# One program per engine for both halves of a linear-attention and ternary feed-forward layer, with the first feed-forward block prepared inside the first half

## What was changed

All engines get one program that holds both halves, in one block, and the PSUM banks and SBUF of the two halves lie over each other at fixed offsets, guarded by semaphores instead of the end of the first block. The first two sub-blocks of `xmid` are loaded into `xb` ahead of the last ternary unit's store. The squares, folds and statistics of feed-forward block 0 stand in sub-block 14 (`last2`), its centring, scaling and operand sums at the start of sub-block 15, ahead of that sub-block's residual addition. The first seven weight units are loaded in sub-block 15. The absolute sums move from sub-blocks 0 to 6 (five in each) to sub-blocks 1 to 5 (seven or six in each), the threshold from the end of sub-block 6 to that of 5, and with it every ternary unit one sub-block earlier. The first weight units are loaded only when `wos` is there. The steady loop of the second half is not changed, but for bank names. In the diff below indentation alone is not shown as a change.

```diff
-ABS_PER_SUB = 5
+ABS_OF_SUB = {1: (0, 7), 2: (7, 14), 3: (14, 20), 4: (20, 26), 5: (26, 32)}
 TERN_PER_SUB = 4
-THETA_SUB = 6
+THETA_SUB = 5
...
 def abs_units(i):
-    return range(min(i * ABS_PER_SUB, NUNIT), min((i + 1) * ABS_PER_SUB, NUNIT))
+    return range(*ABS_OF_SUB.get(i, (0, 0)))
...
+        ps = lambda n: stk.enter_context(nc.psum_tensor(n, [128, SUB], F32))
+        pb = [ps(f"pb{j}") for j in range(4)]
+        pv = [ps(f"pv{j}") for j in range(2)]
+        psm = ps("psm")
+        stsq = ps("stsq")
+        fa = [psm, pv[1]]
+        fb = pv[0]
+        fc = stsq
+        ga = [pb[0], pb[1]]
+        gb = pb[2]
+        gc = pb[3]
...
+        sb("arena", [128, 205 * 256], F32)
+        at = lambda n, s, d, o: nc.alloc_sbuf_tensor_at(n, s, d, offset=base + o)
...
+        def sync(e):
...
+            for i in range(nsub):
+                if i == 0:
                     e.wait_ge(s_amm, 16)
+                    e.wait_ge(s_w["wo"], 16)
                     for k in range(3):
                         load_unit(k)
+                if i == nsub - 1:
+                    for j in (0, 1):
+                        e.wait_ge(s_wst[j], 16 * (NUNIT // 2))
+                    load_wur(0)
+                    e.wait_ge(s_p, 8 * nsub)
+                    for u in (1, 2, 3, 4):
+                        load_wur(u)
+                    e.wait_ge(s_v, 8 * nsub)
+                    for u in (5, 6):
+                        load_wur(u)
...
-                e.wait_ge(s_xm, 16 * nsub)
...
+        def gpsimd(e):
...
             for u in range(NUNIT):
+                if u == NUNIT - 1:
+                    e.wait_ge(s_t0, NUNIT)
+                    e.wait_ge(s_xm, 16 * 2)
+                    for t in (0, 1):
+                        e.dma_start(xb[:, :, t * SUB:(t + 1) * SUB], cols(xmid, t)).then_inc(s_fx0[t], 16)
                 e.wait_ge(s_tern, u + 1)
                 e.dma_start(unit_out(u), wt[u % 2][:]).then_inc(s_wst[u % 2], 16)
-                for j in (0, 1):
-                    e.wait_ge(s_wst[j], 16 * (NUNIT // 2))
...
+            def stats1(j):
                 e.wait_ge(s_fold, 2 * j + 2)
+                if j == nsub - 1:
+                    e.wait_ge(s_mean, 2)
+                    e.wait_ge(s_fmsq, 2)
+                    e.wait_ge(s_fvar, 2)
...
+            def fstats(j, t):
+                n = 2 * j + t
+                e.wait_ge(s_ffold, 2 * n + 2)
+                if n >= 1:
+                    e.wait_ge(s_mean, n)
+                    e.wait_ge(s_fmsq, n)
+                    e.wait_ge(s_fvar, n)
+                else:
+                    e.wait_ge(s_cen, nsub - 1)
+                    e.wait_ge(s_var, nsub - 1)
...
+                bm, bs = (psm, stsq) if j == 0 else (fc, fb)
+                e.matmul(bm[:], oneM[:], ffold[0][:], start=True, stop=True).then_inc(s_fst, 1)
+                e.matmul(bs[:], oneM[:], ffold[1][:], start=True, stop=True).then_inc(s_fst, 1)
...
                     mm.then_inc(s_v, 1)
+                if i == nsub - 2:
+                    fstats(0, 0)
                 e.wait_ge(s_pe, 8 * (i + 1))
...
                         mm.then_inc(s_g, 1)
+                    if do == 3 and i == nsub - 2:
+                        fstats(0, 1)
                     if do == 5 and i + 1 < nsub:
-                        stats(i + 1)
+                        stats1(i + 1)
...
-                stats(0, 0)
-                stats(0, 1)
+            e.wait_ge(s_cen, nsub)
+            e.wait_ge(s_var, nsub)
+            e.wait_ge(s_go, 8 * nsub)
...
+        def scalar(e):
...
+                last2 = i == nsub - 2
...
+                    if do == 5 and last2:
+                        squares1(i + 1)
...
+                    if do == 1 and last2:
+                        fsquares(0, 0)
+                    if do == 3 and i + 1 < nsub and not last2:
+                        squares1(i + 1)
...
+                if last2:
+                    means(0, 0)
+                    fsquares(0, 1)
...
+                    if do == 3 and last2:
+                        means(0, 1)
                 if i + 1 < nsub:
                     mean_sq(i + 1)
+                    rstd1(i + 1)
+                if last2:
+                    rows_rstd(0)
...
+        def vector(e):
...
+                if i == nsub - 1:
+                    fcenter(0, 0, 0)
+                    fnorm(0, 0, 0)
+                    fcenter(0, 0, 1)
+                    fnorm(0, 0, 1)
+                    fcenter(0, 1, 0)
+                    fnorm(0, 1, 0)
+                    sums(0, 3)
+                    fcenter(0, 1, 1)
+                    fnorm(0, 1, 1)
+                    sums(0, 1)
+                    sums(0, 2)
+                    sums(0, 4)
                 e.wait_ge(s_xn, i + 1)
                 e.tensor_tensor(xfb[:], xfb[:], xns[i % 2][:], ALU.add).then_inc(s_xadd, 1)
...
                 if i + 1 < nsub:
                     fold_x(i + 1)
                     fold_sq(i + 1)
+                if last2:
+                    fchunks(0, 0, 0)
+                    fchunks(0, 0, 1)
+                    fvar(0, 0)
                 e.wait_ge(s_S, i + 1)
...
+                if last2:
+                    fchunks(0, 1, 0)
                 for dc in range(DC):
...
+                    if last2 and dc == 0:
+                        fchunks(0, 1, 1)
+                    if last2 and dc == 2:
+                        fvar(0, 1)
...
-            with nc.Block() as block:
-                block.sync(sync2)
-                block.gpsimd(gpsimd2)
-                block.tensor(tensor2)
-                block.scalar(scalar2)
-                block.vector(vector2)
+        with nc.Block() as block:
+            block.sync(sync)
+            block.gpsimd(gpsimd)
+            block.tensor(tensor)
+            block.scalar(scalar)
+            block.vector(vector)
```

More of the change, by code:

```diff
@@ L605, in build_core_program @@
         unit_2 = lambda q, r: 16 * (q // 4) + 8 + 2 * (q % 4) + r
+        s_fx0 = [sem("s_fx0_0"), sem("s_fx0_1")]
         s_fx = sem("s_fx")
@@ new lines, in build_core_program @@
+        ps = lambda n: stk.enter_context(nc.psum_tensor(n, [128, SUB], F32))
[9 more added lines that the diff above has]
+        gc = pb[3]
+        ones1f = sb("ones1f", [1, 128], F32)
+        onecol = sb("onecol", [128, 1], F32)
+        mask = sb("mask", [128, 128], F32)
+        cdiff = sb("cdiff", [128, 128], F32)
@@ new lines, in build_core_program @@
+        cind = sb("cind", [128, 128], F32)
+        ldec = sb("ldec", [1, 1], F32)
+        lncol = sb("lncol", [128, 1], F32)
+        thr = sb("thr", [1, 2], F32)
+        pcol = sb("pcol", [128, NUNIT], F32)
+        inv = sb("inv", [128, 2], F32)
+        rcol = sb("rcol", [128, 1], F32)
+        KB = 1024
+        base = -(-nc.sbuf_base // 32) * 32
+        sb("arena", [128, 205 * 256], F32)
+        at = lambda n, s, d, o: nc.alloc_sbuf_tensor_at(n, s, d, offset=base + o)
+        prep = at("prep", [128, 38 * 512], BF16, 0)
@@ new lines, in build_core_program @@
+        xf = [at("xf0", [128, DC, SUB], F32, 38 * KB), at("xf1", [128, DC, SUB], F32, 142 * KB)]
+        sq = at("sq", [128, DC, SUB], BF16, 54 * KB)
+        xns = [at("xns0", [128, DC, SUB], BF16, 62 * KB), at("xns1", [128, DC, SUB], BF16, 158 * KB)]
+        f4 = at("f4", [128, 4, SUB], F32, 70 * KB)
+        xc = at("xc", [128, DC, SUB], BF16, 70 * KB)
+        wa = at("wa", [128, DC, D], BF16, 78 * KB)
+        wvs = at("wvs", [128, DC, D], BF16, 94 * KB)
+        wgs = at("wgs", [128, DC, D], BF16, 110 * KB)
@@ new lines, in build_core_program @@
+        wos = at("wos", [128, DC, D], BF16, 126 * KB)
+        qs = at("qs", [128, DC, SUB], BF16, 166 * KB)
+        gs = at("gs", [128, DC, SUB], BF16, 174 * KB)
+        vs = at("vs", [128, 4, D], BF16, 182 * KB)
+        xmo = at("xmo", [128, DC, SUB], BF16, 190 * KB)
+        smt = at("smt", [128, 4, 128], BF16, 198 * KB)
+        rows_m = at("rows_m", [128, SUB], BF16, 199 * KB)
+        rows_r = at("rows_r", [128, SUB], BF16, 200 * KB)
+        foldb = [at(f"foldb{k}", [128, SUB], BF16, (201 + k) * KB) for k in (0, 1)]
@@ new lines, in build_core_program @@
+        wqn = bass.AP(prep, 0, [[38 * 512, 128], [D, DC], [1, D]])
+        wkn = bass.AP(prep, DC * D, [[38 * 512, 128], [D, DC], [1, D]])
+        stg = [at(f"stg{j}", [128, 2048], F32, 8 * j * KB) for j in range(3)]
+        wt = [at(f"wt{j}", [128, 7 * BL], BF16, (24 + 7 * j) * KB) for j in (0, 1)]
+        xb = at("xb", [128, DC, BLK], BF16, 0)
+        fsq = at("fsq", [128, DC, SUB], BF16, 16 * KB)
+        mean = [at(f"mean{t}", [128, SUB], F32, (24 + 2 * t) * KB) for t in (0, 1)]
+        msq = at("msq", [128, SUB], F32, 28 * KB)
@@ new lines, in build_core_program @@
+        rstd = [at(f"rstd{t}", [128, SUB], F32, (30 + 2 * t) * KB) for t in (0, 1)]
+        xop = at("xop", [128, 7, 4, SUB], F16, 38 * KB)
+        a21 = at("a21", [128, 4, SUB], F16, 66 * KB)
+        ff4 = at("ff4", [128, 4, SUB], F32, 70 * KB)
```

(240 more changed lines are left out.)

1652 lines of the change are left out of this document (678 added, 974 removed).

## The program it belongs to

```python
# x: (32, 2048, 1024); each core has 4 of the 32 sequences
def attn(x, W_q, W_k, W_v, W_g, W_o, log_decay):        # chunks of 32 tokens
    Q, K, V = x @ W_q.T, x @ W_k.T, x @ W_v.T
    decay = sigmoid(log_decay[0])
    mask = where(diff >= 0, decay ** diff, 0)            # diff = i - j in a chunk
    S = einsum('bncd,bnkd->bnck', Qc, Kc) * mask         # no softmax
    O = einsum('bnck,bnkd->bncd', S, Vc)
    return (sigmoid(x @ W_g.T) * O) @ W_o.T + x

def ffn(x, W1, b1, W2, b2):
    def ternary(w):
        scale = maximum(mean(abs(w)), 1e-8)
        return clip(round(w / scale), -1, 1)             # value used
    h = gelu(x @ ternary(W1).T + b1)                     # 4096 hidden
    return h @ ternary(W2).T + b2

x = x + attn(layernorm(x), ...)
x = x + ffn(layernorm(x), ...)
```

## The kernel as it stood

| | |
|---|---|
| time, median of 3 runs | 2744.51 us |
| lowest | 2742.22 us |
| profiled execution's span, slowest core | 2740.6 us |
| spans of the 8 cores | 2733.1 to 2740.6 us |
| mean granted TensorE clock of the cores | 0.978 to 0.981 |
| TensorE busy | 2578.5 us, 94% |
| VectorE busy | 1659.9 us, 61% |
| ScalarE busy | 1204.8 us, 44% |
| first 70 us: TensorE clock, DMA | 0.88, 179 GB/s |
| 1030 to 1060 us: TensorE, VectorE, ScalarE busy | 0.00, 5.69, 4.99 us |
| 1060 to 1100 us: TensorE, VectorE, ScalarE busy | 4.39, 33.59, 8.72 us |
| 1100 to 1320 us: TensorE, VectorE, ScalarE busy | 212.41, 139.06, 100.70 us |

### Profiler output for the unedited kernel

One profiled execution on the slowest core, in us unless ns is written; L12 is line 12 of the kernel. 1 busy time (PEld: TensorE's weight loads), 2 busy tenths in 40 slices (PEclk: granted clock), 3 DMA queues, 4 the chain that ended last, 5 costly groups with the idle time before them and its releaser, 6 DMA issues.

```text
span 2740.6 us, 40958 instructions; the slowest of 8 cores (2733.1 to 2740.6 us)
## 1 busy us (share of the span) xinstructions
PE 2578.5 (94%) x12486; PEld 1164.3 (42%) x12486; DVE 1659.9 (61%) x2188; ACT 1204.8 (44%) x1716; POOL 79.2 (3%) x119
## 2 busy tenths in 40 slices
PE   5999999999999990999999999999999999999998
PEld 2444444444444440344444444444444444444443
DVE  2544555677777735567557557557567557557543
ACT  2455554444554422542642642642542642642541
POOL 1000000000000000000000000000000000000000
PEclk8999999999999995999999999999999999999999
DMA  9744442466655303223422423433433423423322
GB/s 178 208 139 154 139 139 77 126 160 172 168 138 157 104 23 108 85 90 102 148 91 104 145 91 108 141 96 106 139 97 114 133 93 114 137 89 114 113 89 89
DMA packets 108353, 329.95 MB, mean 120 GB/s; under 512 B 8562, under 2 KB 25202, under 8 KB 99954
## 3 DMA queue, kind: packets, MB, share of 16 engines
q1 hardware_dynamic: 80706, 235.06, 27.6%
q0 software_dynamic: 27440, 92.28, 12.1%
HBM read 272.78 MB, written 65.01 MB: 123 GB/s over the span
## 4 chain that ended last, share of the span: by engine, by line
PE 48%; DVE 9%; issue 3%; ACT 1%; DMA 1%; DVEq 0%; ACTq 0%; POOL 0%; POOLq 0%
PE fa L779 16%; PE ga L811 11%; PE fc L779 9%; PE gc L811 5%; PE fb L779 4%; PE gb L811 3%; DVE ff L1007 3%; DVE ff L1009 1%; DVE acc L1139 1%; DVE ff L1026 1%; DMA xb<-xmid 1%; DVE acc L1117 1%; ACT fsq L874 1%; DVE xop L1040 0%; DVE ffold L1011 0%
## 5 line engine op out<-in xcount | busy, mean ns | idle before, releaser
L779 PE MATMUL fa<-xop,wur 128*128 128x512 f16 x2048 | 489.7, 379 | 7.6 <-DVE xop L1040 6.4
L811 PE MATMUL ga<-hop,wur 128*128 128x512 bf16 x2048 | 473.3, 379 | 17.9 <-DVE acc L1139 15.3
L811 PEld LDWEIGHTS ga<-hop,wur 128*128 128x128 fp8e4 x2048 | 199.1, 98 | 265.2 <-issue 31.7
L779 PEld LDWEIGHTS fa<-xop,wur 128*128 128x128 fp8e4 x2048 | 193.6, 97 | 260.1 <-issue 41.8
L779 PE MATMUL fc<-xop,wur 128*128 128x512 f16 x1024 | 263.3, 379 | 16.8 <-DVE xop L1051 15.3
L811 PE MATMUL gc<-hop,wur 128*128 128x512 bf16 x1024 | 248.1, 386 | 20.0 <-DVE acc L1139 14.8
L327 PE MATMUL pb<-xns,wgs 128*128 128x512 bf16 x1024 | 239.3, 379 | 0.0
L354 PE MATMUL pb<-qs,wos 128*128 128x512 bf16 x1024 | 226.2, 379 | 2.5 <-DMA wos<-wo_t 2.2
L294 PE MATMUL pb<-xns,wa 128*128 128x512 bf16 x1024 | 225.3, 381 | 1.8 <-ACT wa L413 0.9
L305 PE MATMUL pb<-wvs,xns 128*128 128x512 bf16 x1024 | 223.6, 379 | 0.0
L950 ACT COPY t<-fa 128x512 f32<-128x512 f32 x128 | 72.7, 568 | 299.3 <-PE fa L779 299.3
(11 more groups left out here) (121 smaller groups left out, 3205.6 us busy)
## 6 DMA issues: line engine op xcount, KB each, us to landing
wur<-wq SPq DMA_DIRECT2D x256, 448.0 KB, 3.6
prep<-wu_t SPq DMA_DIRECT2D x64, 1024.0 KB, 6.1
xf<-x_t SPq DMA_DIRECT2D x64, 512.0 KB, 5.0
out_t<-acc POOLq DMA_DIRECT2D x32, 1024.0 KB, 5.0
xmid<-xmo SPq DMA_DIRECT2D x16, 1024.0 KB, 9.2
xb<-xmid POOLq DMA_DIRECT2D x8, 2048.0 KB, 18.7
xr<-xmid POOLq DMA_DIRECT2D x32, 512.0 KB, 7.9
wq<-prep POOLq DMA_DIRECT2D x32, 448.0 KB, 6.3
```

Of the source, the lines that this page charges most:

```text
L779: mm = e.matmul(bank[:], w[:, OP[P], kc, :], xop[:, OP[P], kc, :], start=(P in (1, 2, 5) and kc == 0), stop=(kc == 3), skip_group_check=True)
L811: mm = e.matmul(bank[:], wur[unit_2(q, k // 4) % RING][:, OP[P], k % 4, :], hop[:, k, OP[P], :], start=(P in (1, 2, 5) and k == 0), stop=( ...
```

## Forecast, written ahead of the run

TensorE was taken to set the time of both halves, except at the boundary. 75 exposed, less 4.5 waits, 2.5 first group and table, 1 statistics, plus 1 weights, gives 68 us: 2744.5 - 68 = 2676 us, range 2667 to 2692.

## Timing with the edit

Faster: a run takes 2.7% less time than it did.

The changed kernel takes 2671.69 us (median of 4 runs, 2670.72 to 2672.05), the kernel before 2742.22 us beside it (median of 3 runs, 2741.83 to 2744.51): 70.5 us less. The ratio is 0.9726, with a 95% interval of 0.9688 to 0.9765, in which the 0.974 of the two medians lies. Executions in which the cores of one die or both ran at a lower granted clock than usual are left out of every time and ratio from here on; with the one of 3200.53 us the median of the kernel before is 2743.36 us. The profiled execution has a span of 2669.9 us on its slowest core, against 2740.6 us before.

The account below looks back on a forecast made before the run.

Parts of the forecast that it names:

- both sub-blocks have room: Last two sub-blocks of first half: VectorE, 23.3 us busy in 60, fits 17 us of folds, then about 24 us.
- some 15 us: Early load of the first block, issued ahead of the last weight unit: time left until its squares are wanted.
- The outcome that the prediction feared most: Load lands 15 to 20 us late, TensorE waits mid-sub-block; only some 48 us won, 2696 us; within 2% had chance 0.10.
- 4.5 us of waits: Last sub-block but one: TensorE reaches statistics matmuls before the second fold is done; estimated 3 to 6 us of waits.
- 1 us of matmuls: Statistics matmuls of the moved preparation that stay on TensorE's path, about 1 us.
- 5.6 us of matmuls that stay: Boundary between halves: 26 feed-forward matmuls within the 80.6 us stay, at 0.86 us for four.
- 2.5 us for filling the first group and for ScalarE's change of table: First feed-forward group has nothing behind it to fill waits for ScalarE and VectorE, plus table change: 2 to 3 us.
- 1 us, for one wait for weights: Start of the kernel: one wait for weights of about 2 us may shrink; counted as 1 us gained.
- 75: Boundary between halves: about 75 us of the 80.6 us chain of load, folding, normalising and operands are exposed.

## Review

### Why the prediction was right, and where its terms were off

**The main cause.** TensorE stood nearly still for 80.6 us between the two halves while the first feed-forward block was loaded, normalised and made into operands; 6.3 us are left of it. With all of that preparation put back behind the last sub-block, but still in one program for each engine, the kernel took 2739.5 us, the time of before less 0.15%. So nearly all of the 70.5 us is the chain that was hidden, and next to nothing is the merging of the programs.

**What the hiding is made of.** With the load early but the engines' work at the boundary the kernel took 2713.6 us: the load was worth 25.9 us. With only centring, scaling and sums at the boundary it took 2695.23 us: squares, folds and statistics were worth 18.4 us, net of the 7 to 9 us by which they lengthen sub-block 14 where they are now. Moving the last part as well gave 2671.69: 23.5 us, for about 24 us of VectorE work (between two chips, on which the kernel before took 2744.06 and 2742.22 us).

**That both sub-blocks have room held, but for sub-block 14 it was read from the wrong stretch.** The prediction took the 23.3 us that VectorE was busy in the 60 us ahead of the boundary as room for 17 us of folds in sub-block 14, the last but one of the first half's 16, and 24 us of centring, scaling and sums in sub-block 15. Those 60 us are nearly all sub-block 15. It took its 24 us and did not get longer: VectorE was busy in it for 39.0 us, against 16.1 us with all of the preparation put back behind it, and it lasted 59.0 us against 59.1 before. In sub-block 14 VectorE had been busy for 44.6 of 60 us. It is 34.3 of 59.4 us once the ternary units end a sub-block earlier, as the kernel with all of the preparation put back shows, and 52.1 us with the folds and the rest of the moved statistics. They fitted in length, but not without making TensorE wait.

**The load arrived in time, with little to spare.** The prediction gave it some 15 us. On the slowest core it was issued at 905.5 us, its first part landed 14.5 us later, and the squares that need it began 15.3 us after the issue, without a wait of ScalarE. The outcome that the prediction feared most, a load 15 to 20 us late, did not occur on any core. With the load early and no statistics in it, sub-block 14 kept its 59.4 us.

**The step that was sized too low is the cost inside sub-block 14.** The prediction had 4.5 us of waits and 1 us of matmuls. The waits are 4.6 us, and the longer one is in the place that it named: TensorE, in order, reached the second pair of statistics matmuls 3.2 us before VectorE had finished the fold. But the sub-block grew by 8.7 us on the slowest core, from 59.4 to 68.1 us, and took 66.7 to 67.0 us on the seven others. The term that was missing is the clock: after the 3.2 us wait the granted clock over 940 to 952 us was 0.72, which mixes the levels of 1.2 and 2.4 GHz, and eight gate matmuls took 3.62 us instead of 1.89. With the second pair of statistics matmuls two gate products later in TensorE's program the granted clock stayed at 1.00 and the sub-block took 63.5 us on every core, against 66.7 to 68.1. This agrees with the Trainium skill, "TensorE: Matmul & The Clock Gate", section "What's actually happening": it says that a gate lets through a part of the clock's pulses according to how busy the array was of late.

**The start of the second half was sized close.** The prediction counted 5.6 us of matmuls that stay and 2.5 us for filling the first group and for ScalarE's change of table, so 72.5 us won; it was 74.3. There are 24 such matmuls and not 26 (two of those counted belong to the group that ends the stretch), 5.2 us, and one wait of 1.09 us. So the change of table, 1.28 us long and ahead of the activation in that wait's chain, cost TensorE 1.09 us at most. The Trainium skill, "ScalarE: Activation LUTs", section "What ACT_TABLE_LOAD costs", gives about 1283 ns for the load, as the trace shows, and about 1380 ns more for a drain at each switch. The trace does not show that second part: at one switch in sub-block 14 the activation ahead of the load ended at 937.22 us, the load ran from 937.24 to 938.52 us, and the next activation began at 938.53 us. The measurement decides.

**The gain ahead of the boundary was sized too low, and only a part of what the slowest cores show is the change's.** The prediction had 1 us, for one wait for weights. In sub-block 0 it was 2.3 us on the slowest core and 1.3 to 2.9 us over the eight; on the slowest core 2.2 us of it is a wait of the output projection for its weights `wos`, while the first feed-forward weight units were loading beside them. Sub-block 0 was as short in the kernel before with only the new timetable of the weight units (59.4 us on every core), so this comes from the timetable and not from the merging. What it is worth in the kernel's time that run left open (ratio 0.9992, 0.9963 to 1.0021); together with the merging it is 0.15% (0.05 to 0.26). Another 1.3 us in sub-blocks 1 to 13 and 1.2 us ahead of sub-block 0 lie within what the cores of one kernel differ by.

**The sum, and what in it was luck.** Predicted 75 - 4.5 - 2.5 - 1 + 1 = 68 us; the account of the two slowest cores is 74.3 - 8.7 + 3.6 + 1.2 + 0.1 + 0.2 = 70.7 us. The cost of sub-block 14 was 3.2 us too small; the boundary (1.8 us), the gain from sub-block 0 to 13 (2.6 us) and the small rest (1.5 us) were too small the other way. That these errors have opposite signs, and that they leave 2.7 us between forecast and account, is luck and no precision of the forecast. The forecast also started from 2744.5 us, 2.3 us above the 2742.22 us of the kernel before.

**What stays open.** Why the same waits in sub-block 14 cost one core 1.1 us or more beyond the others. Nor was it tried whether the rest of the waits in sub-block 14 goes when the fold itself stands elsewhere on VectorE. The load of `xmid` and that of the first seven weight units were only moved together.

### What to carry to other kernels

Where one engine sets the time in two stages and idles between them, cost the boundary by the chain that stands in it, and look in the last rounds of the first stage for engines with that much idle time, in each round by itself: here VectorE was busy for 44.6 of 60 us in the last but one and for under 24 in the last. What was hidden there was won nearly in full, part by part. The merging of programs that made it possible was by itself worth little. When work of an engine off the path is woven into a full stage, place what the bounding engine must take up of it late in that engine's order: here the lower clock added two to three microseconds to waits of 4.6 us, 3.2 us of them in one piece.

### What the runs showed of the hardware that was not expected

- TensorE's granted clock fell after a single wait of 3.23 us (and one of 1.36 us 13 us earlier) in an otherwise full stretch; after one of 1.56 us, with the same 1.36 us ahead of it, it did not. The loss behind the same waits (4.6 to 4.7 us) was not the same on all cores: sub-block 14 took 66.7 to 67.0 us on seven cores and 68.1 us on one, where the granted clock over 940 to 952 us was 0.72, against 0.86 on core 0.
- A load of 2 MB cost TensorE nothing in a full sub-block: it took 59.4 us with the load in it (79 GB/s in all) and 59.4 us without (44 GB/s).
- A change of ScalarE's table took 1.28 us in all: the activation ahead of it ended 0.02 us before it began, and the next one began 0.01 us after it had ended.
